# A dense pass over all nodes of a graph network: small layer-norm operations issued once for two half chunks, plain operations for the means, longer rings

## The chip, the cores and the metric

One Trainium2 chip, one core. The metric is the device time of one execution of the whole program, in microseconds; lower is better. The engines are TensorE (PE in the profile), VectorE (DVE), ScalarE (ACT), GpSimd (POOL) and SyncE (SP), which here only issues DMAs. Each has its own queue of instructions, works through it in order, and meets the others through semaphores.

## The reference

50,000 nodes of 256 features, 12,500 edges, everything in float32. Four graph layers follow one another, each with a residual and a layer norm:

```python
x = _layernorm(x + _L0_gnn_ref(...))   # GIN: x + sum over edges, two linear layers with batch norm and relu
x = _layernorm(x + _L1_gnn_ref(...))   # GAT: nonzero only for nodes with an outgoing edge
x = _layernorm(x + _L2_gnn_ref(...))   # attention: nonzero only for nodes with an incoming edge
x = _layernorm(x + _L3_gnn_ref(...))   # GAT with self loops: elu(agg + bias)
```

A node without edges gets nothing from layers 1 and 2, and only its own product from layer 3. For such a node all is dense: u = x + relu(batch norm), x1 = norm(u), x2 = norm(x1), x3 = norm(x2), out = norm(x3 + elu(x3 @ W + bias)). As norm of a norm is again an affine function of u, x1, x2 and x3 are all `u * r_k + nm_k`, with three factors r_k from the variance of u and nm_k = -r_k * mean.

## The kernel before

The program runs passes one after another, with a barrier between: sorting the edges, the edge sums of layer 0, its MLP (`mlp`), the dense pass over all nodes (`nodes`), and then passes over the edges alone for layers 1, 2 and 3, which overwrite the rows of nodes with edges. Only `nodes` is touched.

`nodes` works on 100 chunks of 500 nodes (125 partitions x 4 rows), in 200 half chunks ("tiles") of 125 x 2 x 256. What is done for one tile, with the lag in iterations that `run_stages` gives each step:

- SP, once for two tiles (a turn c): `store_out` of chunk c-8 waits until both tiles' outs are done; `store` of chunk c-4 waits for x1 and x2 of it; `load` of chunk c waits until relu is through with the buffer of y and add with that of x. They stand in SP's queue in this order: two DMAs of out, two of x1, two of x2 (X in the trace), one of y, two of x, 500 KB each of the five.
- ACT: `relu` (lag 0) makes z from y; `rsqrt1` (3) makes r from the variances with Ln and Exp (L776, L777), three factors for each of 2 rows; `third` (5) makes x3; `copy_x3` (7) takes the transposed x3 from PSUM; `exps` (9) is the exponential of elu; `rsqrt2` (12) makes the factor of the last norm.
- PE: transposes z back (1), transposes x3 (6), multiplies with W (8). It is never last here.
- DVE: `add` (2) makes u; `stats1`, `aggregate1`, `variances1` (2) give mean and variance of u and the three q; `means` (4) gives the three nm; `elus` (9); `stats2`, `aggregate2`, `variances2` (11); `outs` (13) makes the output.
- POOL: `first_two` (5) makes x1 and x2 in four instructions; `add` (10) makes v = elu + x3.

`run_stages` writes, for each iteration t, every step of the list in the order of the list, with the tile t - lag. So the order in DVE's queue in one iteration is outs, add, stats2, elus, stats1, aggregate2, means, aggregate1, variances2, variances1; in ACT's: rsqrt2, exps, copy_x3, third, rsqrt1, relu; in POOL's: add, first_two. The body of the loop is eight iterations long, and begins and ends with some iterations written out. Buffers are rings of RING = 4 tiles, x3's of LONG = 8; y has two buffers of a chunk each. `at.slot(n)` is the tile's number modulo n, `at.count(per, plus)` the value that a semaphore has when tiles up to this one are done.

```python
run_stages(sp, [(8, store_out), (4, store), (0, load)], NCH, NCH, unroll=2)
run_stages(dve, [(13, outs), (2, add), (11, stats2), (9, elus), (2, stats1), (11, aggregate2), (4, means), (2, aggregate1),
                 (11, variances2), (2, variances1)], tiles, tiles, LONG, LONG)
```

Of the kernel before, what the change touches and what calls it, by code (L numbers as in the profile page):

```python
# [35 lines left out]
P = 125  # L36
# [1076 lines left out]
def nodes(nc, env, d):  # L1113
# [15 lines left out]
    q, lnq, r, nm = (ph.sb(n, [P, RING, 3, J]) for n in ("q", "lnq", "r", "nm"))  # L1129
    st2, mv2 = ph.sb("stats2", [P, RING, J, 6]), ph.sb("mv2", [P, RING, J, 2])  # L1130
# [11 lines left out]
    with nc.Block() as block:  # L1142
# [33 lines left out]
        def _(pe):  # L1176
# [18 lines left out]
            def product(at):  # L1195
# [8 lines left out]
                mm.then_inc(s_xp, 1)  # L1204
            run_stages(pe, [(8, product), (6, turn_x3), (1, turn_z)], tiles, tiles, LONG, LONG)

        @block.scalar
        def _(act):
            def relu(at):
                s, c, h = at.slot(RING), at.slot(RING) // 2, at.slot(2)  # L1210
                act.wait_ge(s_y[c], at.uses(RING, 16, 16))
                wait(act, s_zp, at.count(1, 1 - RING))
                for m in range(KH):
                    act.activation(z[:, s, m, :], y[:, c, m, HC * h:HC * h + HC], ACT.Relu, bias=aff[:, 3, m:m + 1],  # L1214
                                   scale=aff[:, 2, m:m + 1]).then_inc(s_z, 1)

            def rsqrt1(at):
                s = at.slot(RING)
                act.wait_ge(s_q, at.count(3, 3))
                wait(act, s_x1, at.count(J, J - J * RING))  # L1220
                wait(act, s_x2, at.count(J, J - J * RING))
                wait(act, s_nm, at.count(1, 1 - RING))
                ch = Chain(act, c_ra, at.count(2))
                rsqrt(act, ch, r[:, s, :, :], lnq[:, s, :, :], q[:, s, :, :])
                act.sem_inc(s_r, 1)

            def third(at):
                s = at.slot(RING)
                act.wait_ge(s_nm, at.count(1, 1))
                wait(act, s_t3, at.count(1, 1 - LONG))  # L1230
                wait(act, s_v, at.count(1, 1 - LONG))
                for j in range(J):
                    act.activation(x3[:, at.slot(LONG), j, :], u[:, s, j, :], ACT.Identity, bias=nm[:, s, 2, j:j + 1],
                                   scale=r[:, s, 2, j:j + 1]).then_inc(s_x3, 1)
# [12 lines left out]

            def rsqrt2(at):
                s = at.slot(RING)
                act.wait_ge(s_q2, at.count(1, 1))  # L1250
                wait(act, s_out, at.count(J, J - J * RING))
                ch = Chain(act, c_rb, at.count(2))
                rsqrt(act, ch, r2[:, s, :], lnq2[:, s, :], q2[:, s, :])
                act.sem_inc(s_r2, 1)
            run_stages(act, [(12, rsqrt2), (9, exps), (7, copy_x3), (5, third), (3, rsqrt1), (0, relu)], tiles, tiles, LONG, LONG)

        @block.vector
        def _(dve):
            def add(at):
                s, c, b = at.slot(RING), at.slot(RING) // 2, at.slot(2)  # L1260
                dve.wait_ge(s_zp, at.count(1, 1))
                dve.wait_ge(s_x[c], at.uses(RING, 32, 32))
                wait(dve, s_x1, at.count(J, J - J * RING))
                wait(dve, s_x2, at.count(J, J - J * RING))
                wait(dve, s_x3, at.count(J, J - J * RING))
                dve.tensor_tensor(u[:, s, :, :], zp[:, b, :, :], x[:, s, :, :], ALU.add).then_inc(s_u, 1)

            def stats_of(rows, s_rows, st, s_st, s_mv):
                def stats(at):
# [3 lines left out]
                    for j in range(J):  # L1273
                        dve.bn_stats(st[:, s, j, :], rows[:, s, j, :]).then_inc(s_st, 1)
                return stats

            def moments_of(st, s_st, mv, s_mv, s_used, per=1):
                def aggregate(at):
                    s = at.slot(RING)
                    wait(dve, s_used, at.count(per, per - per * RING))  # L1280
                    dve.wait_ge(s_st, at.count(J, J))
                    dve.sem_inc(s_hold, 1)
                    for j in range(J):
                        dve.bn_aggr(mv[:, s, j, :], st[:, s, j, :]).then_inc(s_mv, 1)
                return aggregate

            def variances1(at):
                s = at.slot(RING)
                dve.wait_ge(s_mv1, at.count(J, J))
                wait(dve, s_r, at.count(1, 1 - RING))  # L1290
                for k, (m, a) in enumerate(((1.0, EPS), (1.0 + EPS, EPS * EPS), (1.0 + EPS + EPS * EPS, EPS ** 3))):
                    dve.tensor_scalar(q[:, s, k, :], mv[:, s, :, 1], m, a, ALU.mult, ALU.add).then_inc(s_q, 1)

            def means(at):
                s = at.slot(RING)
                dve.wait_ge(s_r, at.count(1, 1))
                wait(dve, s_x1, at.count(J, J - J * RING))
                wait(dve, s_x2, at.count(J, J - J * RING))
                wait(dve, s_x3, at.count(J, J - J * RING))
                dve.scalar_tensor_tensor(out=nm[:, s, :, :], in0=r[:, s, :, :], scalar=-1.0,  # L1300
                                         in1=mv[:, s, :, 0].unsqueeze(1).broadcast_to([P, 3, J]), op0=ALU.mult, op1=ALU.mult).then_inc(s_nm, 1)

            def elus(at):
# [1083 lines left out]
```

## Time and profile before

| | us |
|---|---|
| median of 3 runs | 5054.67 (5049.72 to 5056.97) |
| the profiled execution | 5055.55 |
| its span, first to last instruction | 5053.8 |
| of it the pass `nodes` | from about 1763 to 2759 |

Over the whole span PE is busy 66%, DVE 73%, ACT 54%, POOL 64%. These are averages over passes with different limits, and say little about this one; the rows below are of the pass alone. In a timeline, a row's number in brackets is the time the engine stood idle before it and what released it. An instruction that waits inside itself, for a resource of the hardware, shows no idle time but a longer duration: so an instruction's duration is compared with the same one elsewhere. Instructions of one engine overlap a little (the next starts before the last has written everything), so costs are taken from start to start.

### The profile page before, as it was taken

The numbers are of one execution on the slowest core, as the hardware profiler recorded it, in microseconds if no ns is written. First come the engines' busy times: TensorE is split into PE (matmuls) and PEld (weight loads), VectorE is DVE, ScalarE is ACT, GpSimd is POOL, SyncE is SP. The second block draws the span as 40 slices with busy tenths as digits, with TensorE's granted clock in tenths as the row PEclk, the third lists the DMA queues.
The fourth block names the chain that finished last, engine by engine and source line by source line (L and its number), as shares of the span: only waits on it lengthen the run. The fifth ranks groups of instructions, "written<-read, shape, count | busy, mean of one in ns | idle before, by whom it ended". The sixth has DMA issues, their size and how long they took to land. (4 is left out here: it accounts for less than half of the span.)

```text
span 5053.8 us, 93726 instructions
## 1 busy us (share of the span) xinstructions
PE 3329.1 (66%) x16903; PEld 2581.7 (51%) x16903; DVE 3669.6 (73%) x12819; ACT 2722.4 (54%) x6433; POOL 3223.5 (64%) x3127
## 2 busy tenths in 40 slices
PE   4999644459999887777776666666696776760000
PEld 2899622238888755555554555554686444540000
DVE  7788633345555599999998877777456993229998
ACT  0777422226666588788885666666342554433333
POOL 0466588854343367777776788888774346756777
PEclk9999855569999999999998776666898778995555
DMA  0788533324444488888886233333453334652222
GB/s 26 209 238 237 155 79 79 79 78 162 162 162 162 147 267 261 261 262 261 261 261 196 73 77 78 78 78 77 110 128 82 85 89 121 170 136 81 76 76 63
DMA packets 443985, 718.00 MB, mean 142 GB/s; under 512 B 177627, under 2 KB 288278, under 8 KB 443836
## 3 DMA queue, kind: packets, MB, share of 16 engines
q1 hardware_dynamic: 257212, 542.65, 35.4%
q0 software_dynamic: 186624, 173.97, 14.5%
q14 instruction: 130, 1.06, 0.1%
q8 instruction: 19, 0.31, 0.0%
HBM read 350.75 MB, written 373.17 MB: 143 GB/s over the span
## 5 line engine op out<-in xcount | busy, mean ns | idle before, releaser
L1201 PE MATMUL nodes_xp<-w_self,nodes_x3T 128*125 128x256 f32 x1600 | 449.0, 403 | 231.4 <-DVE nodes_elu L1307 231.4
L1073 POOL TENSOR_TENSOR mlp_r_parts<-mlp_r,mlp_r_parts 128x500 fp32r<-128x500 f32 x200 | 253.5, 1268 | 402.2 <-ACT mlp_r_parts L1059 392.8
L1337 POOL TENSOR_SCALAR nodes_x<-nodes_u,nodes_r,nodes_nm 125x256 f32<-125x256 f32 x800 | 447.1, 571 | 79.1 <-DVE nodes_nm L1300 79.1
L1201 PEld LDWEIGHTS nodes_xp<-w_self,nodes_x3T 128*125 128x125 f32 x1600 | 268.9, 188 | 311.4 <-issue 195.5
L1345 POOL TENSOR_TENSOR nodes_v<-nodes_elu,nodes_x 125x512 f32<-125x512 f32 x200 | 253.5, 1267 | 223.2 <-DVE nodes_elu L1307 222.0
L767 PE MATMUL gram<-gin_both,gin_am 125*128 125x257 f32 x404 | 206.3, 666 | 267.6 <-DVE gin_both L750 267.6
L1792 PE MATMUL self_cps<-self_acc,carry 125*125 125x260 f32 x2 | 1.2, 719 | 488.6 <-DVE self_acc L1777 488.6
L1098 DVE BATCH_NORM_STATS2 mlp_stats<-mlp_y 128x500 f32 (+1 forms) x200 | 136.3, 682 | 254.0 <-ACT mlp_y L1049 254.0
L177 POOL DMA_INDIRECT by_src<-rank_recs,rank_place x100 | 119.6, 1196 | 290.9 <-DVE rank_recs L496 290.3
L767 PEld LDWEIGHTS gram<-gin_both,gin_am 125*128 125x128 f32 x404 | 118.2, 322 | 355.7 <-issue 336.8
L1012 PE MATMUL mlp_y<-mlp_hT,mlp_w 128*128 128x500 f32 x1200 | 296.9, 396 | 1.8 <-DVE mlp_hT L1092 1.0
L1012 PE MATMUL mlp_y<-mlp_r_parts,mlp_w 128*128 128x500 f32 x1200 | 287.4, 388 | 0.8 <-ACT mlp_y L1049 0.8
L556 PE MATMUL gram<-rank_xc 125*128 125x257 f32 (+1 forms) x1600 | 279.1, 328 | 0.0
L556 PEld LDWEIGHTS gram<-rank_xc 125*128 125x128 f32 x1600 | 249.2, 191 | 22.4
L177 POOL DMA_INDIRECT H<-att_x,write x101 | 124.2, 1229 | 213.3 <-ACT att_x L956 212.4
L720 DVE SCALAR_TENSOR_TENSOR gin_acc<-gin_acc,same,gin_msg 125x256 f32<-125x256 f32 x100 | 48.5, 485 | 287.5 <-ACT gin_msg L692 206.9
L1057 ACT ACTIVATE mlp_r<-mlp_y,affine 128x500 f32<-128x500 f32 x200 | 153.8, 769 | 179.8 <-PE mlp_y L1012 179.8
L1792 PEld LDWEIGHTS self_cps<-self_acc,carry 125*125 125x125 f32 x2 | 0.5, 309 | 488.9 <-DVE self_acc L1777 488.9
L1012 PEld LDWEIGHTS mlp_y<-mlp_r_parts,mlp_w 128*128 128x128 f32 x1200 | 225.3, 188 | 47.3 <-POOL mlp_r_parts L1073 1.1
L1214 ACT ACTIVATE nodes_z<-nodes_y,affine 128x250 f32<-128x250 f32 x400 | 216.2, 588 | 50.1 <-ACT nodes_r L777 39.3
L1429 PE MATMUL gat_tp<-ident,gat_xd 125*128 125x125 f32 x200 | 57.6, 384 | 280.8 <-issue 226.0
L1012 PEld LDWEIGHTS mlp_y<-mlp_hT,mlp_w 128*128 128x128 f32 x1200 | 218.0, 188 | 41.4 <-DVE mlp_hT L1092 1.3
(384 smaller groups left out, 12567.1 us busy)
## 6 DMA issues: line engine op xcount, KB each, us to landing
X<-nodes_x SPq DMA_DIRECT2D x200, 448.0 KB
Y<-mlp_y SPq DMA_DIRECT2D x100, 500.0 KB
nodes_y<-Y SPq DMA_DIRECT2D x100, 500.0 KB
rank_xin<-x SPq DMA_DIRECT2D x100, 448.0 KB
H<-rank_xc SPq DMA_DIRECT2D x100, 448.0 KB
mlp_h<-H SPq DMA_DIRECT2D x100, 448.0 KB
nodes_x<-x SPq DMA_DIRECT2D x100, 448.0 KB
out<-nodes_out SPq DMA_DIRECT2D x100, 448.0 KB
```

What stands on the lines that cost most here:

```text
L177: self.pool.indirect_dma_start(table, bass.IndirectOffsetOnAxis(index, 0), rows, None, bounds_check=self.bound, oob_is_err=False).then_inc ...
L556: mm = pe.matmul(gram[:, m, 128 * m:F + 1], xc[:, s, j, 128 * m:128 * m + 128], xc[:, s, j, 128 * m:F + 1], start=False, stop=True, skip_g ...
L767: mm = pe.matmul(gram[:, m, 0:F + 1], am[:, s, 128 * m:128 * m + 128], both[:, s, 0:F + 1], start=False, stop=True, skip_group_check=True)
L1012: mm = pe.matmul(out[:, m, 0:CH], w[:, a, k, 128 * m:128 * m + 128], rows[:, s, b, k, :], start=((k, a, b) == terms[0]), stop=((k, a, b) = ...
L1057: act.activation(r[:, s, m, :], y1[:, m, 0:CH], ACT.Relu, bias=aff[:, 1, m:m + 1], scale=aff[:, 0, m:m + 1]).then_inc(s_r, 1)
L1073: pool.tensor_tensor(rp[:, s, 1, m, :], r[:, s, m, :], rp[:, s, 0, m, :], ALU.subtract).then_inc(s_rp, 1)
L1098: dve.bn_stats(stats[:, m, at.col, :].rearrange("p o n -> p (o n)"), y[:, s, m, :]).then_inc(s_st, 1)
L1201: pe.matmul(xp[:, b, j, :], x3T[:, s, k, P * j:P * j + P], w_self[:, k, 0:F], start=(k == 0), stop=False)
L1214: act.activation(z[:, s, m, :], y[:, c, m, HC * h:HC * h + HC], ACT.Relu, bias=aff[:, 3, m:m + 1], scale=aff[:, 2, m:m + 1]).then_inc(s_z, 1)
L1337: pool.tensor_scalar(dst[:, s, j, :], u[:, s, j, :], r[:, s, k, j:j + 1], nm[:, s, k, j:j + 1], ALU.mult, ALU.add).then_inc(done, 1)
L1345: pool.tensor_tensor(v[:, s, :, :], el[:, s, :, :], x3[:, at.slot(LONG), :, :], ALU.add).then_inc(s_v, 1)
L1429: pe.transpose(tp[:, b, k, 0:P], xd[:, s, 128 * k:128 * k + 128], env["ident"][0:P, 0:P])
```

## The change

The diff touches `nodes` only. Three of the small steps of DVE, `variances1`, `means` and `variances2`, and both rsqrt steps of ACT are wrapped in `pairs_only`: they issue instructions only for odd tiles, for that tile and the one before it together, with twice the elements. `means` was one instruction with a broadcast operand, for three factors; it becomes three plain ones, one for each factor, without a broadcast. The rings of u and mv grow from 4 to 8 tiles. All that comes after the pairs on ACT, PE, DVE and POOL gets a lag greater by one: third 6, turn_x3 7, copy_x3 8, product 9, elus and exps 10, POOL's first_two 6 and add 11, the second norm's steps 12, rsqrt2 13, outs 14. relu, DVE's add, the first norm's steps up to means, and all of SP's lags stay. The waits count pairs where they counted tiles.

```diff
@@ nodes @@
-    x, u = ph.sb("x", [P, RING, J, F]), ph.sb("u", [P, RING, J, F])
+    x, u = ph.sb("x", [P, RING, J, F]), ph.sb("u", [P, LONG, J, F])
...
-    st, mv = ph.sb("stats", [P, RING, J, 6]), ph.sb("mv", [P, RING, J, 2])
+    st, mv = ph.sb("stats", [P, RING, J, 6]), ph.sb("mv", [P, LONG, J, 2])
...
+    def both_long(at):
+        return slice(at.slot(LONG) - 1, at.slot(LONG) + 1)
+
+    def both(at):
+        return slice(at.slot(RING) - 1, at.slot(RING) + 1)
+
+    def pairs_only(step):
+        return lambda at: step(at) if at.slot(PAIR) == 1 else None
@@ tensor @@
-            run_stages(pe, [(8, product), (6, turn_x3), (1, turn_z)], tiles, tiles, LONG, LONG)
+            run_stages(pe, [(9, product), (7, turn_x3), (1, turn_z)], tiles, tiles, LONG, LONG)
@@ scalar @@
+            @pairs_only
             def rsqrt1(at):
-                s = at.slot(RING)
-                act.wait_ge(s_q, at.count(3, 3))
+                p = both(at)
+                act.wait_ge(s_q, at.uses(PAIR, 3, 3))
...
-                rsqrt(act, ch, r[:, s, :, :], lnq[:, s, :, :], q[:, s, :, :])
+                rsqrt(act, ch, r[:, p, :, :], lnq[:, p, :, :], q[:, p, :, :])
...
-            run_stages(act, [(12, rsqrt2), (9, exps), (7, copy_x3), (5, third), (3, rsqrt1), (0, relu)], tiles, tiles, LONG, LONG)
+            run_stages(act, [(13, rsqrt2), (10, exps), (8, copy_x3), (6, third), (3, rsqrt1), (0, relu)], tiles, tiles, LONG, LONG)
@@ vector @@
-                for k, (m, a) in enumerate(((1.0, EPS), (1.0 + EPS, EPS * EPS), (1.0 + EPS + EPS * EPS, EPS ** 3))):
-                    dve.tensor_scalar(q[:, s, k, :], mv[:, s, :, 1], m, a, ALU.mult, ALU.add).then_inc(s_q, 1)
+                    dve.tensor_scalar(q[:, p, k, :], mv[:, both_long(at), :, 1], m, a, ALU.mult, ALU.add).then_inc(s_q, 1)
...
+            @pairs_only
             def means(at):
-                s = at.slot(RING)
-                dve.wait_ge(s_r, at.count(1, 1))
+                p = both(at)
+                dve.wait_ge(s_r, at.uses(PAIR, 1, 1))
...
-                dve.scalar_tensor_tensor(out=nm[:, s, :, :], in0=r[:, s, :, :], scalar=-1.0,
-                                         in1=mv[:, s, :, 0].unsqueeze(1).broadcast_to([P, 3, J]), op0=ALU.mult, op1=ALU.mult).then_inc(s_nm, 1)
+                for k in range(3):
+                    dve.scalar_tensor_tensor(out=nm[:, p, k, :], in0=r[:, p, k, :], scalar=-1.0,
+                                             in1=mv[:, both_long(at), :, 0], op0=ALU.mult, op1=ALU.mult).then_inc(s_nm, 1)
...
+            @pairs_only
             def variances2(at):
...
-                dve.tensor_scalar(q2[:, s, :], mv2[:, s, :, 1], EPS, None, ALU.add).then_inc(s_q2, 1)
+                dve.tensor_scalar(q2[:, p, :], mv2[:, p, :, 1], EPS, None, ALU.add).then_inc(s_q2, 1)
...
-            run_stages(dve, [(13, outs), (2, add), (11, stats2), (9, elus), (2, stats1), (11, aggregate2), (4, means), (2, aggregate1),
-                             (11, variances2), (2, variances1)], tiles, tiles, LONG, LONG)
+            run_stages(dve, [(14, outs), (2, add), (12, stats2), (10, elus), (2, stats1), (12, aggregate2), (4, means), (2, aggregate1),
+                             (12, variances2), (2, variances1)], tiles, tiles, LONG, LONG)
@@ gpsimd @@
-            run_stages(pool, [(10, add), (5, first_two)], tiles, tiles, LONG, LONG)
+            run_stages(pool, [(11, add), (6, first_two)], tiles, tiles, LONG, LONG)
```

## Rows read from the trace of the kernel before

**Rows 1.** Windows: us, busy of PE, PEld, DVE, ACT, POOL, PEclk, DMA share, GB/s.

```profile
2300.00:2400.00 100.00, 74.50 (x364) 50.42 (x364) 99.40 (x348) 80.56 (x206) 71.06 (x102) 1.00 0.86 262
```

**Rows 2.** Timeline of DVE: start us, us, engine line op tiles xcount.

```profile
2300.32 0.67 DVE L1307 SCALAR_TENSOR_TENSOR nodes_elu<-nodes_exp,nodes_xp 125x512 f32<-125x512 f32 x1
...
2301.72 0.80 DVE L1300 SCALAR_TENSOR_TENSOR nodes_nm<-nodes_r,nodes_mv 125x6 f32<-125x6 f32 x1
2302.44 0.24 DVE L1284 BATCH_NORM_AGGREGATE nodes_mv<-nodes_stats 125x2 f32<-125x6 f32 x2
2302.60 0.13 DVE L1314 TENSOR_SCALAR nodes_q<-nodes_mv 125x2 f32<-125x2 f32 x1
2302.71 0.32 DVE L1292 TENSOR_SCALAR nodes_q<-nodes_mv 125x2 f32<-125x2 f32 x3
2302.94 1.08 DVE L1321 TENSOR_SCALAR nodes_out<-nodes_v,nodes_mv,nodes_r 125x256 f32<-125x256 f32 x2
2303.95 0.67 DVE L1266 TENSOR_TENSOR nodes_u<-nodes_zp,nodes_x 125x512 f32<-125x512 f32 x1
...
2305.20 0.67 DVE L1307 SCALAR_TENSOR_TENSOR nodes_elu<-nodes_exp,nodes_xp 125x512 f32<-125x512 f32 x1
```

**Rows 3.** Timeline of DVE where its loop turns over.

```profile
2288.43 0.91 DVE L1321 TENSOR_SCALAR nodes_out<-nodes_v,nodes_mv,nodes_r 125x256 f32<-125x256 f32 x2 [0.30 <-issue]
```

**Rows 4.** Line L1300 over the pass: duration ns min/median/max.

```profile
L1300 DVE SCALAR_TENSOR_TENSOR nodes_nm<-nodes_r,nodes_mv x200: 126/791/840, 1776.0 to 2734.4; 125x6 f32<-125x6 f32 x100
```

**Rows 5.** Timeline of POOL beside the DVE iteration of rows 2.

```profile
2301.23 1.27 POOL L1345 TENSOR_TENSOR nodes_v<-nodes_elu,nodes_x 125x512 f32<-125x512 f32 x1 [1.12 <-DVE nodes_elu L1307]
2302.75 2.23 POOL L1337 TENSOR_SCALAR nodes_x<-nodes_u,nodes_r,nodes_nm 125x256 f32<-125x256 f32 x4 [0.26 <-DVE nodes_nm L1300]
```

**Rows 6.** Timelines of DVE and POOL while the pipeline empties.

```profile
2745.08 1.17 DVE L1314 TENSOR_SCALAR nodes_q<-nodes_mv 125x2 f32<-125x2 f32 x1
2746.17 0.72 DVE L1321 TENSOR_SCALAR nodes_out<-nodes_v,nodes_mv,nodes_r 125x256 f32<-125x256 f32 x2
...
2744.97 1.26 POOL L1345 TENSOR_TENSOR nodes_v<-nodes_elu,nodes_x 125x512 f32<-125x512 f32 x1 [2.15 <-DVE nodes_elu L1307]
```

**Rows 7.** Timeline of ACT.

```profile
2302.84 0.20 ACT L776 ACTIVATE nodes_lnq<-nodes_q 125x2 f32<-125x2 f32 x1 [0.51 <-DVE nodes_q L1314]
2303.07 0.20 ACT L777 ACTIVATE nodes_r<-nodes_lnq 125x2 f32<-125x2 f32 x1
2303.45 0.69 ACT L1246 ACTIVATE nodes_exp<-nodes_xp,minus 125x512 f32<-125x512 f32 x1 [0.18 <-ACT nodes_r L777]
...
2304.49 1.10 ACT L1233 ACTIVATE nodes_x<-nodes_u,nodes_nm,nodes_r 125x256 f32<-125x256 f32 x2
...
2306.11 1.08 ACT L1214 ACTIVATE nodes_z<-nodes_y,affine 128x250 f32<-128x250 f32 x2 [0.17 <-ACT nodes_r L777]
...
2310.97 1.08 ACT L1214 ACTIVATE nodes_z<-nodes_y,affine 128x250 f32<-128x250 f32 x2 [0.26 <-ACT nodes_r L777]
```

**Rows 8.** Timeline of SP's queue.

```profile
2303.43 1.03 SPq L1148 DMA_DIRECT2D nodes_y<-Y  x1
...
2309.07 0.86 SPq L1158 DMA_DIRECT2D out<-nodes_out  x2
...
2313.11 1.08 SPq L1148 DMA_DIRECT2D nodes_y<-Y  x1
```

**Rows 9.** Timelines of SP and ACT while the pipeline fills.

```profile
1782.24 1.20 SPq L1148 DMA_DIRECT2D nodes_y<-Y  x1
...
1789.27 1.08 ACT L1214 ACTIVATE nodes_z<-nodes_y,affine 128x250 f32<-128x250 f32 x2 [2.86 <-DMA nodes_y<-Y]
1790.25 0.66 ACT L1246 ACTIVATE nodes_exp<-nodes_xp,minus 125x512 f32<-125x512 f32 x1
```

**Rows 10.** Windows from the issue of y on, columns as in rows 1.

```profile
2313.10:2318.75 5.65, 4.45 (x24) 3.04 (x24) 5.65 (x20) 4.71 (x12) 4.27 (x7) 1.00 0.93 274
2318.75:2319.50 0.75, 0.66 (x7) 0.47 (x4) 0.75 (x3) 0.75 (x2) 0.75 (x2) 1.00 0.40 126
```

More of the change, by code:

```diff
@@ L1127, in nodes @@
     el, v, out = ph.sb("elu", [P, RING, J, F]), ph.sb("v", [P, RING, J, F]), ph.sb("out", [P, RING, J, F])
-    st, mv = ph.sb("stats", [P, RING, J, 6]), ph.sb("mv", [P, RING, J, 2])
-    q, lnq, r, nm = (ph.sb(n, [P, RING, 3, J]) for n in ("q", "lnq", "r", "nm"))
+    st, mv = ph.sb("stats", [P, RING, J, 6]), ph.sb("mv", [P, LONG, J, 2])
+    q, lnq, r = (ph.sb(n, [P, RING, 3, J]) for n in ("q", "lnq", "r"))
+    nm = ph.sb("nm", [P, RING, 3, J])
+    PAIR = 2
+    def both_long(at):
[4 more added lines that the diff above has]
+        return lambda at: step(at) if at.slot(PAIR) == 1 else None
     st2, mv2 = ph.sb("stats2", [P, RING, J, 6]), ph.sb("mv2", [P, RING, J, 2])
@@ L1232, in third @@
                 for j in range(J):
-                    act.activation(x3[:, at.slot(LONG), j, :], u[:, s, j, :], ACT.Identity, bias=nm[:, s, 2, j:j + 1],
+                    act.activation(x3[:, at.slot(LONG), j, :], u[:, at.slot(LONG), j, :], ACT.Identity, bias=nm[:, s, 2, j:j + 1],
                                    scale=r[:, s, 2, j:j + 1]).then_inc(s_x3, 1)
@@ L1262, in add, with stats_of @@
                 dve.wait_ge(s_x[c], at.uses(RING, 32, 32))
[L1263 to L1268, printed above, removed]
+                wait(dve, s_x1, at.count(J, J - J * LONG))
+                wait(dve, s_x2, at.count(J, J - J * LONG))
+                wait(dve, s_x3, at.count(J, J - J * LONG))
+                dve.tensor_tensor(u[:, at.slot(LONG), :, :], zp[:, b, :, :], x[:, s, :, :], ALU.add).then_inc(s_u, 1)
+            def stats_of(rows, ring, s_rows, st, s_st, s_mv):
                 def stats(at):
@@ L1273, in stats, with moments_of @@
                     for j in range(J):
-                        dve.bn_stats(st[:, s, j, :], rows[:, s, j, :]).then_inc(s_st, 1)
+                        dve.bn_stats(st[:, s, j, :], rows[:, at.slot(ring), j, :]).then_inc(s_st, 1)
                 return stats
-            def moments_of(st, s_st, mv, s_mv, s_used, per=1):
+            def moments_of(st, s_st, mv, ring, s_mv, free):
                 def aggregate(at):
                     s = at.slot(RING)
-                    wait(dve, s_used, at.count(per, per - per * RING))
+                    free(at)
                     dve.wait_ge(s_st, at.count(J, J))
@@ L1283, in aggregate @@
                     for j in range(J):
-                        dve.bn_aggr(mv[:, s, j, :], st[:, s, j, :]).then_inc(s_mv, 1)
+                        dve.bn_aggr(mv[:, at.slot(ring), j, :], st[:, s, j, :]).then_inc(s_mv, 1)
                 return aggregate
+            @pairs_only
             def variances1(at):
-                s = at.slot(RING)
+                p = both(at)
                 dve.wait_ge(s_mv1, at.count(J, J))
-                wait(dve, s_r, at.count(1, 1 - RING))
+                wait(dve, s_r, at.uses(PAIR, 1, 1 - RING // PAIR))
                 for k, (m, a) in enumerate(((1.0, EPS), (1.0 + EPS, EPS * EPS), (1.0 + EPS + EPS * EPS, EPS ** 3))):
-                    dve.tensor_scalar(q[:, s, k, :], mv[:, s, :, 1], m, a, ALU.mult, ALU.add).then_inc(s_q, 1)
+                    dve.tensor_scalar(q[:, p, k, :], mv[:, both_long(at), :, 1], m, a, ALU.mult, ALU.add).then_inc(s_q, 1)
+            @pairs_only
             def means(at):
-                s = at.slot(RING)
-                dve.wait_ge(s_r, at.count(1, 1))
+                p = both(at)
+                dve.wait_ge(s_r, at.uses(PAIR, 1, 1))
                 wait(dve, s_x1, at.count(J, J - J * RING))
@@ L1308, in elus @@
                                          scalar=1.0, in1=xp[:, b, :, :].rearrange("p j f -> p (j f)"), op0=ALU.min, op1=ALU.max).then_inc(s_el, 1)
+            @pairs_only
             def variances2(at):
-                s = at.slot(RING)
+                p = both(at)
                 dve.wait_ge(s_mv2, at.count(J, J))
-                wait(dve, s_r2, at.count(1, 1 - RING))
-                dve.tensor_scalar(q2[:, s, :], mv2[:, s, :, 1], EPS, None, ALU.add).then_inc(s_q2, 1)
+                wait(dve, s_r2, at.uses(PAIR, 1, 1 - RING // PAIR))
+                dve.tensor_scalar(q2[:, p, :], mv2[:, p, :, 1], EPS, None, ALU.add).then_inc(s_q2, 1)
             def outs(at):
                 s, c = at.slot(RING), at.slot(RING) // 2
-                dve.wait_ge(s_r2, at.count(1, 1))
+                dve.wait_ge(s_r2, at.uses(PAIR, 1, 1))
                 wait(dve, o_o[c], at.uses(RING, 32))
@@ L1322, in outs, with mv_free, mv2_free @@
                                       ALU.subtract, ALU.mult).then_inc(s_out, 1)
-            stats1, stats2 = stats_of(u, s_u, st, s_st1, s_mv1), stats_of(v, s_v, st2, s_st2, s_mv2)
-            aggregate1, aggregate2 = moments_of(st, s_st1, mv, s_mv1, s_nm), moments_of(st2, s_st2, mv2, s_mv2, s_out, J)
-            run_stages(dve, [(13, outs), (2, add), (11, stats2), (9, elus), (2, stats1), (11, aggregate2), (4, means), (2, aggregate1),
-                             (11, variances2), (2, variances1)], tiles, tiles, LONG, LONG)
+            def mv_free(at):
+                wait(dve, s_x1, at.count(J, J - J * LONG))
+                wait(dve, s_x2, at.count(J, J - J * LONG))
+                wait(dve, s_nm, at.uses(PAIR, 3, 3 - 3 * LONG // PAIR))
+            def mv2_free(at):
+                wait(dve, s_out, at.count(J, J - J * RING))
+            stats1, stats2 = stats_of(u, LONG, s_u, st, s_st1, s_mv1), stats_of(v, RING, s_v, st2, s_st2, s_mv2)
+            aggregate1, aggregate2 = moments_of(st, s_st1, mv, LONG, s_mv1, mv_free), moments_of(st2, s_st2, mv2, RING, s_mv2, mv2_free)
+            run_stages(dve, [(14, outs), (2, add), (12, stats2), (10, elus), (2, stats1), (12, aggregate2), (4, means), (2, aggregate1),
+                             (12, variances2), (2, variances1)], tiles, tiles, LONG, LONG)
         @block.gpsimd
```

16 lines of the change are left out of this document (8 added, 8 removed).

## Prediction, made before the changed kernel was run

> **What bounds the kernel now.** I read the windows first, then the timelines of DVE, POOL, ACT and SP over the same few microseconds, then the emptying pipeline and the filling one. The dense pass runs from about 1763 to 2759 us of a span of 5053.8 us. In its steady part DVE is busy 99.4 of 100 us, ACT 80.6, PE 74.5, POOL 71.1, and the DMA engines are busy 86% of the time [rows 1]. So DVE's queue sets the time, and nothing in the change touches any other pass.
>
> One iteration of DVE (one half chunk) takes 4.88 us, elu to elu (2300.32 to 2305.20), so a chunk takes 9.76 us [rows 2]. Each eighth iteration the loop turns over, which costs DVE 0.30 us more [rows 3]: 9.83 us a chunk. From now on a time like +2.18 counts from the start of an elu.
>
> DVE's iteration isn't all work. The `means` instruction has 6 elements, starts at +1.40 and takes 0.80 us; its shortest in the pass is 0.126 us [rows 2, 4]. It ends at 2302.52, and POOL's add (L1345) ran from 2301.23 to 2302.50 [rows 5]: means waits for POOL's instruction to end. In the emptying pipeline the tiny variance (0.13 us else) takes 1.17 us beside the same POOL add, and ends with it, while the two `outs` behind it, with nothing of POOL beside them, take 0.72 us together [rows 6]; in the steady part they take 1.08 us, beside POOL's four x1/x2 instructions of 0.56 us each [rows 2, 5]. So some 0.67 us of means and 0.36 us of outs, 1.0 us of 4.88, is waiting for POOL inside instructions. The Trainium skill ("SBUF — State Buffer", Who interferes with whom) says that a DVE instruction with two SBUF inputs or in a two-port mode and a GpSimd instruction shut each other out for a whole instruction; the trace agrees with the 0.80 against 0.13 us.
>
> **The change part by part.** Say T is the start of the elu in an even DVE iteration, T' that of the odd one behind it. With both lags shifted, means, variances1 and variances2 now all fall into odd iterations, and both rsqrts into even ones of ACT.
>
> Even iteration. No means, no variances. From the elu to aggregate1's place is 1.40, and aggregate1 takes 0.16 (2302.44 to 2302.60) [rows 2], so outs is next at +1.56. But POOL's add runs from +0.91 to +2.18 [rows 5]. The wait doesn't go, it moves from means to outs: the first outs is through some 0.15 after 2.18, the second waits for the first x1 instruction (started at once, as its means are an iteration old, so over by about 2.75) and ends at about 2.89, and the next instruction starts at 2.81. From outs' successor to the next elu is 1.25 (2303.95 to 2305.20) [rows 2]. T' = T + 4.06, where today it is 4.88.
>
> Odd iteration. The first of the three means still ends with POOL's add, at 2.20. The two others cost about 0.077 each, like the three variances1 (2302.71 to 2302.94) [rows 2]; POOL can't be in their way, since it waits for the third. Bounds: 0.07 and 0.13 each [rows 4]. A means instruction with the double number of elements is taken as no longer. variances2 starts at +2.43, and outs could start at +2.77. But outs of the even half chunk (lag 14) is the very next instruction behind variances2 (lag 12, odd) and needs rsqrt2 of that pair; today a whole iteration lies between. From variances2's start ACT needs 0.24 to its Ln, and its Exp ends 0.67 after [rows 2, 7]; with signalling (nothing to 0.18, as ACT's own next instruction waits after that Exp [rows 7]; I take 0.02) outs starts at +3.12. Behind it, add, stats2 and elu all wait. POOL's x1/x2 start 0.23 after the last means [rows 2, 5], at 2.56, and end at 3.12, 3.68, 4.24. Outs at 3.12 waits for the second and the third of them: 3.83 and 4.39, next instruction at 4.31. The next elu is at T' + 5.56.
>
> So DVE alone would need 4.06 + 5.56 = 9.62 us a chunk, 0.2 less than 9.83. ACT and PE lose or keep work.
>
> SP's queue, which the diff doesn't name. SP's turn c is: store out of chunk c-8, store x1 and x2 of chunk c-4, load y and x of chunk c. Its lags stay, while outs, first_two and all between go one iteration later against relu. Today the out store waits for outs in DVE iteration 2c-2; now for outs in iteration 2c-1. Today the y load is issued 4.04 us after the out store (2309.07 to 2313.11), and relu of its chunk starts 7.54 us after its issue (2303.43 to 2310.97) [rows 7, 8]. How long y takes to land: in the filling pipeline relu waited for it, 1782.24 to 1789.27, 7.03 us [rows 9]. In the steady part the DMA engines stay 93% busy until 5.64 us after the issue of y and fall to 40% in the next 0.75 us, with y and the 0.5 MB x load behind it [rows 10], so y is down between some 4.5 (x's 0.5 MB at 274 GB/s take 1.9) and 6.4 us. I take 6.4, the nearest to 7.03. So there are about 1.1 us of slack today, and the change takes an iteration of it.
>
> In the new order: outs of iteration 2c-1 end at T + 2.89; the out store follows 0.17 later (outs end at 2308.90 by rows 2 a period on; SP issues at 2309.07 [rows 8]); y is issued at T + 7.10 and lands at T + 13.5. Without it, relu would start 3.27 after rsqrt2's Ln (2302.84 to 2306.11) [rows 7], that is at T' + 2.67 + 3.27 = T + 10.0. So ACT waits 3.5 us in relu, with exps of iteration 2c+1 queued behind it, and DVE's elu of that iteration behind exps: relu 13.52, exps 0.98 later (1789.27 to 1790.25) [rows 9], 0.69 long [rows 7], elu at T + 15.22. That elu is the odd one of the next chunk, and the next even elu comes 5.56 later: two chunks take 20.78, one 10.39 us. That is above 9.62, so this loop (out store, y load, relu, exps, elu, outs) sets the time. POOL's stores don't: x2 is done at about T + 4.4, and SP comes to it at about T + 5.4.
>
> Longer rings (u, mv) cost nothing beside this: no engine waits today for a free buffer there.
>
> The sum: 10.39 - 9.83 = 0.56 us a chunk, on 92 chunks (the out store gates from turn 8 on): 51.5 us. Emptying the pipeline takes one more iteration, 0 to 4.88, say 4. 5055.55 (the profiled run; its span is 5053.8, and the median of the three runs is 5054.67, so it stands for them) + 55.5 = **5111 us**. With y down in 5.5 us the chunk is 9.94 and the time 5070; with 7.03 it is 10.7 and 5140.
>
> **The rivals.**
> 1. y comes down fast enough. A longer chunk leaves DMA queues emptier, and at 4.8 us or less the y loop (20.78 - 1.6 = 19.2) falls below 9.62 a chunk, and DVE sets it: -0.21 x 100 + 4 = 5038. For it: the lower bound of 4.5. Against: the 7.03 of rows 9, at no higher load, and that out, x1, x2, y and x are still issued in one burst [rows 8, 10]. The Trainium skill ("SBUF — State Buffer", The DMA setup-cost knee) fits a transfer with 2 us plus its bytes at 436 GB/s, by which y would be down after an estimated 3.2 us and this rival would win; the 7.03 us of rows 9 speak against it in a queue of five transfers. Chance 0.10.
> 2. The lock with POOL goes as meant and outs isn't held by rsqrt2 (r2 in time), with y early too. Then outs starts at +2.77, its successor at about 3.75, the chunk is 9.06: -0.77 x 100 + 4 = 4983. It needs two of my steps wrong. Chance 0.04.
> 3. Nothing measurable: the y loop at 5.2 us of landing gives 9.8. Chance 0.08.
> 4. The y loop bites harder: landing over 7.1 us, since all five transfers still go in a burst, or a late relu drags exps of both halves: 10.8 and more, over 5150. Chance 0.06.
> 5. My forecast, the y loop between 9.93 and 10.8: 5068 to 5150. Chance 0.72.
>
> **How the numbers follow.** Predicted 5111, that of case 5. Leaving out rival 1 and 2 (0.14) and the top of rival 4 gives 5045 to 5150 for 8 in 10. A change under 0.2% (10 us) can't be told from none. Faster by more: rivals 1 and 2, 0.14. Within: 0.08. Slower: 0.78.
>
> **What would show it.** In the changed profile relu (L1214's group) waits for DMA y, about 3.5 us a chunk, some 300 us in all; elu waits for ACT's exps, about 0.8 us a chunk, in odd iterations only; the first of three means is still about 0.8 us long and the two others 0.13; outs of the even half waits about 0.3 us for ACT's rsqrt2; DVE's share of the steady part falls to about 90%, the rate of the DMA engines to about 245 GB/s. If relu doesn't wait for DMA, the forecast is wrong in the y load's step; if elu doesn't wait for exps, the wait is absorbed and rival 1's time follows. If outs doesn't wait for ACT, step odd is wrong.

## The result, and the profile after

| | us |
|---|---|
| before, median of 4 runs | 5052.49 |
| changed, median of 4 runs (5101.77 to 5121.77) | 5114.95 |
| ratio | 1.012, 95% interval 1.0098 to 1.0142 |
| predicted | 5111 (5045 to 5150) |
| profiled execution of the changed kernel; its span | 5114.79; 5113.1 |

The changed kernel is 1.2% slower. The pass ends 55.3 us later. The spans of the two profiled executions differ by 59.3 us (5113.1 and 5053.8); the other 4.0 us lie behind the pass, in code that the diff doesn't touch. The rows of the outs in both kernels, before and then after (duration min/median/max, first and last start):

```profile
L1321 DVE TENSOR_SCALAR nodes_out<-nodes_v,nodes_mv,nodes_r x400: 400/575/650, 1804.9 to 2757.8; 125x256 f32<-125x256 f32 x134
```

```profile
L1339 DVE TENSOR_SCALAR nodes_out<-nodes_v,nodes_mv,nodes_r x400: 377/630/1424, 1811.1 to 2813.1; 125x256 f32<-125x256 f32 x134
```

The chunk's time is read from the elus. Between 1900 and 2700 us the kernel before has 163 and the changed one 154, from the first to the last start below: (2697.3 - 1903.4) / 162 x 2 = 9.80 us a chunk, and (2698.2 - 1903.9) / 153 x 2 = 10.38.

```profile
L1307 DVE SCALAR_TENSOR_TENSOR nodes_elu<-nodes_exp,nodes_xp x163: 661/665/667, 1903.4 to 2697.3; 125x512 f32<-125x512 f32 x163
```

```profile
L1324 DVE SCALAR_TENSOR_TENSOR nodes_elu<-nodes_exp,nodes_xp x154: 660/665/689, 1903.9 to 2698.2; 125x512 f32<-125x512 f32 x154
```

The window of that stretch in the changed kernel, with the columns of [rows 1]. DVE is busy 704 of 800 us where it had 99.4 of 100; the DMA rate falls from 262 to 247 GB/s; the granted clock is 0.88, where it was 1.00:

```profile
1900.00:2700.00 800.00, 653.10 (x2775) 432.86 (x2774) 704.02 (x2388) 533.99 (x1232) 546.86 (x771) 0.88 0.81 247
```

In what follows an iteration is named by the elu that it starts with, and runs to the next elu, as in the prediction. DVE's timeline over an odd iteration (from 2303.39) and an even one (from 2308.96), to be laid beside [rows 2]:

```profile
2303.39 0.69 DVE L1324 SCALAR_TENSOR_TENSOR nodes_elu<-nodes_exp,nodes_xp 125x512 f32<-125x512 f32 x1 [1.58 <-ACT nodes_exp L1259]
...
2304.81 0.93 DVE L1317 SCALAR_TENSOR_TENSOR nodes_nm<-nodes_r,nodes_mv 125x4 f32<-125x4 f32 x3
...
2305.82 0.13 DVE L1332 TENSOR_SCALAR nodes_q<-nodes_mv 125x4 f32<-125x4 f32 x1
...
2306.68 1.11 DVE L1339 TENSOR_SCALAR nodes_out<-nodes_v,nodes_mv,nodes_r 125x256 f32<-125x256 f32 x2 [0.42 <-ACTq L1268]
2307.71 0.67 DVE L1280 TENSOR_TENSOR nodes_u<-nodes_zp,nodes_x 125x512 f32<-125x512 f32 x1
...
2308.96 0.66 DVE L1324 SCALAR_TENSOR_TENSOR nodes_elu<-nodes_exp,nodes_xp 125x512 f32<-125x512 f32 x1
...
2310.61 0.98 DVE L1339 TENSOR_SCALAR nodes_out<-nodes_v,nodes_mv,nodes_r 125x256 f32<-125x256 f32 x2
2311.51 0.67 DVE L1280 TENSOR_TENSOR nodes_u<-nodes_zp,nodes_x 125x512 f32<-125x512 f32 x1
...
2313.41 0.69 DVE L1324 SCALAR_TENSOR_TENSOR nodes_elu<-nodes_exp,nodes_xp 125x512 f32<-125x512 f32 x1 [0.56 <-ACT nodes_exp L1259]
```

In the odd iteration means is three instructions of 0.93 us together, the variances follow, then DVE stands idle 0.42 us until ACT's sequencer signals rsqrt2. In the even one outs stands directly behind the aggregates. Before the next odd elu DVE is idle until exps. POOL beside it, which answers to [rows 5]: its x1/x2 follow the add at once in the even iteration.

```profile
2304.31 1.27 POOL L1370 TENSOR_TENSOR nodes_v<-nodes_elu,nodes_x 125x512 f32<-125x512 f32 x1 [1.89 <-DVE nodes_elu L1324]
...
2309.85 1.26 POOL L1370 TENSOR_TENSOR nodes_v<-nodes_elu,nodes_x 125x512 f32<-125x512 f32 x1 [1.65 <-DVE nodes_elu L1324]
2311.10 2.36 POOL L1362 TENSOR_SCALAR nodes_x<-nodes_u,nodes_r,nodes_nm 125x256 f32<-125x256 f32 x4
```

ACT, against [rows 7]: relu, which waited for rsqrt1 only, now waits 2.56 us for the DMA of y, and exps stands behind it; one chunk on, it waits 3.43 us.

```profile
2306.30 0.20 ACT L777 ACTIVATE nodes_r<-nodes_lnq 125x4 f32<-125x4 f32 x1
...
2311.72 1.08 ACT L1226 ACTIVATE nodes_z<-nodes_y,affine 128x250 f32<-128x250 f32 x2 [2.56 <-DMA nodes_y<-Y]
2312.71 0.67 ACT L1259 ACTIVATE nodes_exp<-nodes_xp,minus 125x512 f32<-125x512 f32 x1
```

```profile
2322.70 1.08 ACT L1226 ACTIVATE nodes_z<-nodes_y,affine 128x250 f32<-128x250 f32 x2 [3.43 <-DMA nodes_y<-Y]
```

SP, against [rows 8]. The out store to the y load is still 4.04 us:

```profile
2304.77 1.21 SPq L1160 DMA_DIRECT2D nodes_y<-Y  x1
...
2311.78 0.86 SPq L1170 DMA_DIRECT2D out<-nodes_out  x2
...
2315.82 0.99 SPq L1160 DMA_DIRECT2D nodes_y<-Y  x1
```

The waits of the stretch 1900 to 2700 us (total us, times, longest):

```profile
ACT nodes_z L1226 <- DMA nodes_y<-Y: 215.2, 77, 4.3
...
DVE nodes_elu L1324 <- ACT nodes_exp L1259: 69.2, 63, 2.4
...
DVE nodes_out L1339 <- ACTq L1268: 23.2, 58, 0.4
```

### The profile page after: what moved, and what is told of

Its sections match the earlier page's. It is cut to its first block and busy times, and to the rows that moved or that the text cites. A ratio compares the mean times of both kernels' runs of the same rounds, so it can differ in the third digit from the quotient of the medians.

```text
span 5113.1 us, 92133 instructions
## 1 busy us (share of the span) xinstructions
PE 3437.7 (67%) x16903; PEld 2646.9 (52%) x16903; DVE 3597.8 (70%) x12519; ACT 2631.8 (51%) x6033; POOL 3230.3 (63%) x3127
## 5 line engine op out<-in xcount | busy, mean ns | idle before, releaser
L1213 PE MATMUL nodes_xp<-w_self,nodes_x3T 128*125 128x256 f32 x1600 | 513.2, 449 | 153.3 <-DVE nodes_elu L1324 153.0
L1362 POOL TENSOR_SCALAR nodes_x<-nodes_u,nodes_r,nodes_nm 125x256 f32<-125x256 f32 x800 | 458.1, 584 | 69.3 <-DVE nodes_nm L1317 69.3
L1213 PEld LDWEIGHTS nodes_xp<-w_self,nodes_x3T 128*125 128x125 f32 x1600 | 305.5, 212 | 238.2 <-issue 106.6
L1226 ACT ACTIVATE nodes_z<-nodes_y,affine 128x250 f32<-128x250 f32 x400 | 215.2, 587 | 272.9 <-DMA nodes_y<-Y 272.7
```

The lines of the kernel that those rows point to most:

```text
L1213: pe.matmul(xp[:, b, j, :], x3T[:, s, k, P * j:P * j + P], w_self[:, k, 0:F], start=(k == 0), stop=False)
L1362: pool.tensor_scalar(dst[:, s, j, :], u[:, at.slot(LONG), j, :], r[:, s, k, j:j + 1], nm[:, s, k, j:j + 1], ALU.mult, ALU.add).then_inc(do ...
```

## The experiments

All times are medians; the ratio is against runs of the kernel before on the same chip. "A chunk" is from the elus, as above, between 1900 and 2700 us; for e1, e4, e9 and e10 it is between 1900 and 2600, because their pass ends early (2682 to 2713) and its last elus, while the pipeline empties, follow each other by only 2 to 4 us.

| kernel | us | ratio, 95% interval | us a chunk |
|---|---|---|---|
| changed kernel | 5114.95 | 1.0120 (1.0098 to 1.0142) | 10.38 |
| e1: changed, y load first in SP's turn | 5007.71 | 0.9909 (0.9892 to 0.9925) | 9.41 |
| e2: before, y load first | 5051.23 | 0.9992 (0.9982 to 1.0001) | 9.80 |
| e3: before, lags alone | 5186.59 | 1.0259 (1.0242 to 1.0276) | 11.16 |
| e8: e3, y load first | 5092.43 | 1.0081 (1.0064 to 1.0098) | 10.27 |
| e5: changed, y load last | 5170.89 | 1.0234 (1.0217 to 1.0251) | 10.97 |
| e6: changed, transposes twice | 5104.45 | 1.0109 (1.0092 to 1.0126) | 10.38 |
| e4: e1, variances2 early | 4976.82 | 0.9848 (0.9832 to 0.9865) | 9.00 |
| e9: e1, outs behind add | 4992.57 | 0.9888 (0.9871 to 0.9904) | 9.17 |
| e10: both | 4990.95 | 0.9871 (0.9853 to 0.9889) | 9.25 |

### e1: is the late y load the cause?

```diff
-                wait(sp, s_u, at.count(2, 2 - 4))        # in load, behind y's DMA
...
+            def load_x(at):
+                c = at.slot(2)
+                wait(sp, s_u, at.count(2, 2 - 4))        # and x's DMAs
...
-            run_stages(sp, [(8, store_out), (4, store), (0, load)], NCH, NCH, unroll=2)
+            run_stages(sp, [(0, load), (8, store_out), (4, store), (0, load_x)], NCH, NCH, unroll=2)
```

> The changed kernel, with one edit: in each turn of SP the y load comes first, ahead of the stores (the x load stays last). Theory (the loop of out store, y load, relu, exps, elu sets the chunk's time): y is down long before relu, relu no longer waits for DMA, elu no longer waits for exps, and DVE alone sets the time. By the working of the prediction that is 9.62 us a chunk and 5035 us; with the even iteration as the changed kernel's trace shows it (3.8 us in place of 4.06) 9.37 us a chunk and 5011. Rival A (the lag and SP have nothing to do with it; the pairs themselves, r2 coming late or the three means, cost the time): no change against the changed kernel, 5105 to 5120. Rival B (TensorE at its lower clock in a part of the pass makes exps late): still over 5080, and elu still waits for exps.

5007.71 us: 107 us under the changed kernel and 0.9% under the one before. DVE's timeline (an odd iteration from 2301.31, an even one from 2306.92) has no idle time before an elu, and SP issues y 3.5 us ahead of the out store:

```profile
2301.31 0.67 DVE L1327 SCALAR_TENSOR_TENSOR nodes_elu<-nodes_exp,nodes_xp 125x512 f32<-125x512 f32 x1
...
2304.58 1.16 DVE L1342 TENSOR_SCALAR nodes_out<-nodes_v,nodes_mv,nodes_r 125x256 f32<-125x256 f32 x2
...
2306.92 0.66 DVE L1327 SCALAR_TENSOR_TENSOR nodes_elu<-nodes_exp,nodes_xp 125x512 f32<-125x512 f32 x1
...
2310.75 0.66 DVE L1327 SCALAR_TENSOR_TENSOR nodes_elu<-nodes_exp,nodes_xp 125x512 f32<-125x512 f32 x1
```

```profile
2306.22 0.34 SPq L1160 DMA_DIRECT2D nodes_y<-Y  x1
2309.74 0.87 SPq L1173 DMA_DIRECT2D out<-nodes_out  x2
```

In relu's group DMA is gone from the reasons for idle time; what is left is 0.2 us behind rsqrt1 in 80 of them:

```profile
L1229 ACT ACTIVATE nodes_z<-nodes_y,affine x320: 578/587/600, 1902.5 to 2649.6; 128x250 f32<-128x250 f32 x160
...
  ACT nodes_r L777: 16.5, 80
```

The chunk takes (2598.7 - 1902.1) / 148 x 2 = 9.41 us:

```profile
L1327 DVE SCALAR_TENSOR_TENSOR nodes_elu<-nodes_exp,nodes_xp x149: 659/664/667, 1902.1 to 2598.7; 125x512 f32<-125x512 f32 x149
```

Rival A falls. So does rival B: the granted clock is still only 0.90 between 1900 and 2600, and the time is gone all the same. The 9.41 us are near the 9.37 that DVE's two iterations gave, and 5008 us near the 5011.

### e2: was y late before the change?

The same edit in the kernel before.

> The kernel before with the same edit of SP's order. Theory: y was in time there already (slack 1.1 us), DVE sets the time, so nothing changes: 5045 to 5060. Rival (the order of SP is worth something by itself, through emptier queues or earlier relu): faster than 5040.

5051.23, ratio 0.9992: no difference. The load's place in SP's queue was worth nothing until the lags moved past it.

### e3: the lags alone

```diff
-            run_stages(dve, [(13, outs), (2, add), (11, stats2), (9, elus), ... (11, aggregate2), ... (11, variances2), ...
+            run_stages(dve, [(14, outs), (2, add), (12, stats2), (10, elus), ... (12, aggregate2), ... (12, variances2), ...
```

and likewise on PE, ACT and POOL, with u's ring at 8.

> The kernel before with nothing but the shifted lags and the ring of u at 8 that they need: no pairs, one means instruction a tile. Theory: the y load comes late just as in the changed kernel. Outs end 3.70 after an even elu, y is issued at 7.91, down at 14.3, the odd elu of the next chunk starts at 16.0 and the next even one 4.88 later: 20.9 for two chunks, 10.45 each, 5115 us. Relu waits for DMA. Rival A (the pairs cost it): as the kernel before, 5050 to 5060.

5186.59, 131 us over the kernel before as measured beside it (5055.07). The sign and the place are as expected, and the size is wrong: 11.16 us a chunk, not 10.45. DVE, then ACT, then SP of this kernel:

```profile
2307.14 0.66 DVE L1307 SCALAR_TENSOR_TENSOR nodes_elu<-nodes_exp,nodes_xp 125x512 f32<-125x512 f32 x1
...
2309.96 1.17 DVE L1321 TENSOR_SCALAR nodes_out<-nodes_v,nodes_mv,nodes_r 125x256 f32<-125x256 f32 x2
...
2324.59 0.69 DVE L1307 SCALAR_TENSOR_TENSOR nodes_elu<-nodes_exp,nodes_xp 125x512 f32<-125x512 f32 x1 [1.62 <-ACT nodes_exp L1246]
```

```profile
2322.21 1.08 ACT L1214 ACTIVATE nodes_z<-nodes_y,affine 128x250 f32<-128x250 f32 x2 [3.55 <-DMA nodes_y<-Y]
...
2323.87 0.69 ACT L1246 ACTIVATE nodes_exp<-nodes_xp,minus 125x512 f32<-125x512 f32 x1 [0.25 <-ACT nodes_r L777]
```

```profile
2311.32 0.86 SPq L1158 DMA_DIRECT2D out<-nodes_out  x2
...
2315.36 1.05 SPq L1148 DMA_DIRECT2D nodes_y<-Y  x1
```

Counted through from the even elu at 2307.14: outs end at 2311.13 (+3.99, not 3.70), y is issued at 2315.36, relu starts at 2322.21, but exps only 1.66 later, at 2323.87: without pairs, rsqrt2 stands between relu and the next exps in every iteration. In the changed kernel it isn't there behind the relu that waited (0.99, 2311.72 to 2312.71). The elu starts at 2324.59, +17.45, and with an iteration of 5.16 the two chunks come to 22.6 (on average over the stretch two chunks take 22.3). I had left out the rsqrt2 (0.68) and the longer outs and iteration (0.3 each), and in this pair of chunks the landing was 0.45 longer than I took it. So the pairs, put on top of the lags, gain 72 us (5187 to 5115), and the lags lose 134 (5052 to 5187).

### e8: what the lags cost when y is in time

> The kernel before with the shifted lags (and ring of u at 8), no pairs, and the y load first in SP's turn. The kernel with the lags alone took 5187 us where 5115 were expected; its DVE iterations without an idle wait are 5.16 us, not 4.88, since POOL's x1/x2 now follow its add at once and stand beside variances1 and outs. Theory: y being in time leaves that cost, 10.3 us a chunk against 9.83, about 5105 us. Rival (all the cost of the shifted lags is the late y load): as the kernel before, 5050 to 5060.

5092.43. Of the 134 us, 94 are the late y load and 41 (5092 against 5052) are not. With y in time the pairs gain 85 us on top of the lags (5092 to e1's 5008), more than those 41: the change as a whole was a gain that the late y load turned into a loss. DVE:

```profile
2303.70 0.50 DVE L1295 TENSOR_SCALAR nodes_q<-nodes_mv 125x2 f32<-125x2 f32 x3
2304.26 1.01 DVE L1324 TENSOR_SCALAR nodes_out<-nodes_v,nodes_mv,nodes_r 125x256 f32<-125x256 f32 x2
```

variances1 takes 0.50 us against 0.32 in [rows 2]. POOL's x1 now starts right after POOL's add (at 2303.46), since its means are an iteration old, and so is well under way when variances1 starts at 2303.70; in the kernel before, the wait for means let it start only at 2302.75, when variances1 had started at 2302.71. An iteration is 5.14 us where it was 4.90 on average. That POOL's earlier start is the cause is read from the rows; no run tests it alone. The theory holds (10.27 against 10.3 expected).

### e5: y later still

```diff
-                wait(sp, s_z, at.count(4, 4 - 8))
-                sp.dma_start(y[...], ...)      # y, then x
+                # x first, then
+                wait(sp, s_z, at.count(4, 4 - 8))
+                sp.dma_start(y[...], ...)
```

> The changed kernel with the two loads of a turn swapped: x first, y last. Y is issued about 1.2 us later and 0.5 MB of x stand ahead of it. Theory: the loop over two chunks grows by 1.2 to 1.6 us, the chunk by 0.6 to 0.8: 5170 to 5190 us. Rivals A and B: the time stays within 10 us of the changed kernel's, 5105 to 5125.

5170.89, 56 us over the changed kernel, at the lower end of what was expected; a chunk grows by 0.59 us. The loop goes over two chunks, so it grows by 1.2 us. On average over the stretch, y is issued 5.81 us after the out store where it was 4.06, and relu starts 5.85 us after that issue where it was 6.47. So y is down 1.1 us later: it is issued 1.75 us later, and 0.6 of that is made up in a shorter landing, for which no run shows the reason.

### e6: the clock

In the changed kernel the granted clock goes between full (2.4 GHz) and half (1.2 GHz), 0.88 in the mean; in the kernel before it stays at full in this stretch [rows 1]. Two windows of the changed kernel, at either level:

```profile
2320.00:2325.00 5.00, 5.00 (x12) 2.86 (x13) 3.48 (x12) 2.30 (x5) 3.58 (x5) 0.50 0.75 214
...
2330.00:2335.00 5.00, 3.93 (x19) 2.78 (x20) 4.99 (x16) 3.74 (x10) 3.79 (x6) 1.00 0.57 162
```

This kernel does the four transposes of z a second time into the same place.

> The changed kernel, in which TensorE makes the four transposes of z twice, for nothing but to be busier: four more matmuls of 0.27 us at full clock in each iteration. In the changed kernel the granted clock is 0.85 in this pass, in the kernel before 1.00. Theory (TensorE is nowhere on the loop that sets the time): within 15 us of the changed kernel's 5115, whether or not the clock comes back. Rival B (the lower clock is what makes the changed kernel slow): if the granted clock comes back to 1.0 in this pass, the time falls under 5080.

5104.45, within 15 us. The window and the elus of 1900 to 2700:

```profile
1900.00:2700.00 800.00, 657.98 (x3388) 464.46 (x3388) 703.64 (x2389) 535.09 (x1235) 547.13 (x770) 0.97 0.80 247
```

```profile
L1327 DVE SCALAR_TENSOR_TENSOR nodes_elu<-nodes_exp,nodes_xp x155: 660/666/690, 1900.2 to 2699.5; 125x512 f32<-125x512 f32 x155
```

The granted clock is back at 0.97 and the chunk takes (2699.5 - 1900.2) / 154 x 2 = 10.38 us, as in the changed kernel. The lower clock isn't on the path that sets the chunk. The 10 us between the medians aren't in these chunks: of the 12.2 us between the two profiled spans, 1.9 lie ahead of the pass's last elu (2805.4 and 2803.5), the rest behind it, and the changed kernel's own four runs spread over 20 us.

### e4 and e9: the wait for rsqrt2

```diff
-            run_stages(dve, [(14, outs), (2, add), (12, stats2), (10, elus), (2, stats1), (12, aggregate2), (4, means), (2, aggregate1),
-                             (12, variances2), (2, variances1)], tiles, tiles, LONG, LONG)
+            # e4
+            run_stages(dve, [(14, outs), (2, add), (12, stats2), (10, elus), (12, aggregate2), (2, stats1), (12, variances2), (4, means),
+                             (2, aggregate1), (2, variances1)], tiles, tiles, LONG, LONG)
+            # e9
+            run_stages(dve, [(2, add), (14, outs), (12, stats2), (10, elus), (2, stats1), (12, aggregate2), (4, means), (2, aggregate1),
+                             (12, variances2), (2, variances1)], tiles, tiles, LONG, LONG)
```

> The changed kernel with y first, and in DVE's list aggregate2 and variances2 moved ahead, so that variances2 stands ahead of means: ACT has r2 ready when outs comes. Theory (in the odd iteration outs waits for rsqrt2, which costs it 0.5 us as it also comes to stand beside later instructions of POOL): variances2 takes over the wait for POOL's add, outs starts at about +2.83 after elu instead of +3.3, the chunk falls from 9.29 to 8.75, the time from 5008 to 4955. Rival (the wait for r2 is hidden behind the wait for POOL): 5003 to 5012.

> The changed kernel with y first, and outs behind add in DVE's list (add, outs, stats2, ...) instead of ahead of it. add reads PSUM and one SBUF tensor, which nothing of POOL's should hold up, and it fills the time in which outs waited, for r2 in odd iterations and for POOL's add in even ones. Theory: 0.4 us a chunk from the odd iteration and 0 to 0.4 from the even one (outs then meets the x1 instructions instead): 8.5 to 8.9 a chunk, 4930 to 4970 us. Rival (the r2 wait is hidden anyway, and the lock is only met elsewhere): 5003 to 5012.

e4: 4976.82, 31 us under e1, where 53 were expected. The odd iteration of e4:

```profile
2304.78 0.66 DVE L1327 SCALAR_TENSOR_TENSOR nodes_elu<-nodes_exp,nodes_xp 125x512 f32<-125x512 f32 x1
...
2306.16 0.80 DVE L1335 TENSOR_SCALAR nodes_q<-nodes_mv 125x4 f32<-125x4 f32 x1
...
2307.69 0.99 DVE L1342 TENSOR_SCALAR nodes_out<-nodes_v,nodes_mv,nodes_r 125x256 f32<-125x256 f32 x2
2308.60 0.67 DVE L1283 TENSOR_TENSOR nodes_u<-nodes_zp,nodes_x 125x512 f32<-125x512 f32 x1
```

variances2 (2306.16) has taken over the wait for POOL's add: 0.80 us for an instruction of 0.13. means follows with 0.30 us for three, and outs starts at +2.91 without idle time, against +3.27 in e1. Its successor starts at +3.82. So the rival, that the wait for r2 is hidden, falls. The expectation's 9.29 for e1 had the last elus of the emptying pipeline in it; in the steady part the chunk falls by 0.41 us (9.41 to 9.00), where 0.54 were expected: half of e4's odd iterations take 5.08 us as this one does, the other half 5.25 to 5.28, and in one of those two the loop turns over (0.28 us idle ahead of outs).

e9: 4992.57, 15 us under e1, and so above the 4930 to 4970 that were expected, though the rival falls too. Outs of this odd iteration takes 0.73 us, its length beside an idle POOL in [rows 6], but that of the even one 1.00:

```profile
2303.78 0.73 DVE L1342 TENSOR_SCALAR nodes_out<-nodes_v,nodes_mv,nodes_r 125x256 f32<-125x256 f32 x2
...
2305.09 0.67 DVE L1327 SCALAR_TENSOR_TENSOR nodes_elu<-nodes_exp,nodes_xp 125x512 f32<-125x512 f32 x1
...
2307.52 1.00 DVE L1342 TENSOR_SCALAR nodes_out<-nodes_v,nodes_mv,nodes_r 125x256 f32<-125x256 f32 x2
...
2309.09 0.66 DVE L1327 SCALAR_TENSOR_TENSOR nodes_elu<-nodes_exp,nodes_xp 125x512 f32<-125x512 f32 x1
```

The even iteration, elu to elu, is 4.00 us (2305.09 to 2309.09), longer than e1's 3.83 (2306.92 to 2310.75). Only half of the odd iterations are as short as this one (4.73 to 4.79 us); the others take 5.54 and more. In one of those, add stood idle for 0.46 us and outs took 1.08. On average the odd one gains 0.42 us against e1 and the even one gives 0.18 back: 9.17 us a chunk, not 8.5 to 8.9.

### e10: both

> The changed kernel with y first and both reorderings of DVE's list: variances2 ahead of means, and outs behind add. If what each gained (31 us and 15 us against y first alone) came from different waits, they add up to 4960. If both removed the same wait, the one for rsqrt2 in the odd iteration, the second adds nothing and outs only meets other instructions of POOL: 4970 to 4985. I expect the second, since in both traces outs no longer waits for ACT, and what is left is inside instructions.

4990.95: slower than e4 alone, and 6 us over the range I had given. The two don't add up. More than half of the odd iterations take 5.6 us or more, with outs at 1.1 us on average, where the others take 4.8 to 4.9, with outs at 0.73. In this one, of 5.61 us, variances1 and outs take 0.59 and 1.26 us beside POOL's four instructions (2302.59 to 2304.78), where e4's in the iteration above take 0.32 and 0.99:

```profile
2302.59 0.59 DVE L1310 TENSOR_SCALAR nodes_q<-nodes_mv 125x4 f32<-125x4 f32 x3
...
2303.68 1.26 DVE L1342 TENSOR_SCALAR nodes_out<-nodes_v,nodes_mv,nodes_r 125x256 f32<-125x256 f32 x2
```

That fits the second reading, that both remove the same wait and outs' new place meets other instructions of POOL; it is read from the rows, not tested. e4 is the best kernel of the study, 1.5% under the kernel before.

## Why the prediction was right, point by point

- **The y load sets the chunk.** Shown by e1 (taken away, -107 us), e5 (made worse, +56 us) and e3 (brought about by the lags alone). Predicted 10.39 us a chunk, measured 10.38; predicted 55.5 us for the pass, measured 55.3. That the two agree this closely is in part luck, as the next point shows.
- **Its terms.** From the even elu at 2308.96: outs end at +2.63 (2.89 said), y is issued at +6.86 (7.10), relu starts 6.88 after that (2315.82 to 2322.70; 6.4 said), exps 0.99 after relu (2311.72 to 2312.71; 0.98). This landing is one of the longer ones: over the chunks of 1900 to 2700, relu starts 6.5 us after y's issue on average (4.5 to 7.5). With that average the loop is 2.63 + 0.19 + 4.06 + 6.47 + 0.99 + 0.81 + 5.60 = 20.75 us for two chunks, where 20.78 was said. The 0.26 us by which outs end early are made up by a landing 0.07 longer, an elu 0.09 later behind exps and smaller differences in the other terms. So no term is far off, but that the two chunks agree within 0.03 us is errors that cancel. relu waits 215.2 us in 77 chunks, 2.8 each: 3.5 was said, and over the whole pass 272.7 us where some 300 were. It waits less because ACT, held up through DVE, comes to it later too: the even iteration, its idle time included, takes 4.78 us on average, and I had let ACT arrive as if it took 4.06. elu waits 69.2 us in 63 of the 77 chunks, 0.9 a chunk (0.8 said). DVE is busy 88% (90), 247 GB/s (245).
- **The even iteration was mis-sized.** Outs' successor starts at +2.55, not +2.81. I had let the second outs wait for POOL's first x1 instruction. The rows say that it went ahead of it: outs takes 0.98 us for both, and POOL's four took 2.36 us in place of 2.23. The wait for POOL's add did move from means to outs, as said: outs starts at +1.65 and the first can't end before POOL's add does, at 2311.11.
- **The odd iteration.** variances2 at +2.43 (2.43 said), outs at +3.29 (3.12), its successor at +4.32 (4.31), next elu at +5.57 (5.56; 5.60 on average). Outs starts 0.18 after the Exp ends at 2306.50, the upper bound; I had taken 0.02. It costs nothing, as outs then waits less for POOL. 23.2 us of idle time for it, 0.3 a chunk, as said.
- **The even iteration would have mattered with y in time**: DVE alone needs 9.41 (e1), not 9.62. So rival 1's price of 5038 was 30 us too high; its condition didn't come. Rival 2's was better: its conditions, y early and outs not held by rsqrt2, are what e4 makes, and it takes 9.00 us a chunk and 4977 us where 9.06 and 4983 were said.
- **Three means.** 0.93 us a pair, the first still waiting for POOL. The instruction count isn't what this change is about: the kernel before lost more inside one waiting instruction (0.67 us) than the three steps that the change pairs cost without that wait (variances1 0.23, variances2 0.11, means 0.13).
- **The lags** had in my working only one price, the y load. e8 shows a second one, 41 us without pairs, from POOL standing beside other instructions of DVE. In the changed kernel it is in the measured iterations; the pairs gain 85 us on top of the lags when y is in time (e8 to e1), which is more than this price, but how much of the 85 comes from it isn't shown.

## What to carry to other kernels

When stages of a software pipeline get a greater lag, go through every queue that has stages on both sides of the shift, the one that only issues DMAs above all: a load queued behind a store of a shifted stage is issued an iteration later. Price it as a loop (store, load, wait, the instructions behind it, back to the store) and compare that with the busiest engine. Where two engines hold each other up inside instructions, moving or removing a small instruction moves the wait to the next one of that kind: put a cheap one in front whose result is wanted early.

## What the runs showed of the hardware that I hadn't expected

- The granted clock of TensorE fell from 1.00 [rows 1] to 0.88 in a pass in which TensorE does the same work a chunk. Between 1900 and 2700 us it and its weight loads wait less for elu than before (164 us, against 256), but up to 2.1 us at a time where it was 1.6, and 21 us for the late z come in. The late z isn't all of it: in e1, where y is in time, the clock is still 0.90. A second run of the four transposes in each iteration brought it to 0.97.
- Of an instruction of DVE and one of POOL that want to run side by side, either can go first: the second outs got in ahead of POOL's x1, which took the longer for it. Either way the wait shows in a duration and not as idle time.
- A y load in a burst of five 500 KB transfers took 6.5 us on average from issue to use, relu waiting for it in 77 chunks (6.95 and 6.88 in the two shown: 2304.77 to 2311.72, 2315.82 to 2322.70). The Trainium skill ("SBUF — State Buffer", The DMA setup-cost knee) would give a lone transfer an estimated 3.2 us; the measurement decides.
